# First attention: softmax sums on GpSimd, reciprocals on ScalarE as exp(-ln), gate products among the transposes, value folds behind the key folds

## What was changed

The sum of 8 exponentials per token and head moves from a VectorE reduction to three GpSimd additions (8 to 4, 4 to 2, 2 to 1); the reciprocal moves to ScalarE as the exponential of the negated logarithm, behind the weight split of the same step. `total` has 2 buffers in place of 4. GpSimd's list per batch becomes sum, weight split, multiply. The gate products of a batch (tokens times gate, 8 columns each) move from the scoring loop into the loop that turns the tokens and behind it; two of the four ballast matmuls per batch go from the third batch on, and six are added behind that loop. The value projections come directly behind the key projections, ahead of the query fold; the value fold comes ahead of the first score, and the turning of the folded values one step earlier.

```diff
@@ -134,12 +134,14 @@
     gate, gate_scale, bo_share = sb("gate", [P, E0]), sb("gate_scale", [P, NT]), sb("bo_share", [P, 1])
     wide = [P, TT * H0, CH]
     s = [x[:].rearrange("p t (h c) -> p (t h) c", c=CH) for x in xn]
-    peak, total = ring("peak", RING, wide[:2]), ring("total", RING, wide[:2])
+    peak, total = ring("peak", RING, wide[:2]), ring("total", 2, wide[:2])
+    log_total = sb("log_total", wide[:2])
+    by_four, by_two = sb("by_four", wide[:2] + [4])[:], sb("by_two", wide[:2] + [2])[:]
     attnT = [x[:].rearrange("p t d -> p (t d)") for x in (p.Y, p.x4)]
     own_xn, mask_b = p.x4T[:].rearrange("p (t d) -> p t d", t=TT), sb("mask_b", [P, T], BF16)
     S = {k: p.sem(f"front_{k}") for k in (
 ...
-        "qk_folded", "vo_folded", "qk", "voT", "vo_turned", "vo", "scored", "shifted", "exped", "inverted", "divided", "attn_turned", "attnT", "out",
+        "qk_folded", "vo_folded", "qk", "voT", "vo_turned", "vo", "scored", "shifted", "exped", "totaled", "inverted", "divided", "attn_turned", "attnT", "out",
         "added", "own_var", "own_guess", "own_normed", "own_turned", "own_high", "var2", "guess2", "dve", "act", "gated")}
     x_loaded = [p.sem(f"x_loaded{b}") for b in range(B)]
     fold = latent_operands(p)
@@ -177,11 +179,24 @@
             g.tensor_copy(p.ident_b[:, :], p.ident[:, :])
             g.tensor_copy(mask_b[:, :], p.chunk_mask[:, :]).then_inc(S["masks"], 1)
+            def divide(b):
+
+                pool.wait_ge(S["inverted"], b + 1)
+                g.tensor_tensor(s[b % RING], s[b % RING], total[b % 2][:, :].unsqueeze(2).to_broadcast(wide), ALU.mult).then_inc(S["divided"], 1)
+
+            def add_up(b):
+
+                pool.wait_ge(S["exped"], b + 1)
+                terms = s[b % RING]
+                for i, (width, out) in enumerate(((4, by_four), (2, by_two), (1, total[b % 2][:].unsqueeze(2)))):
+                    g.tensor_tensor(out, terms[:, :, 0:width], terms[:, :, width:2 * width], ALU.add).then_inc(S["totaled"], 1)
+                    pool.wait_ge(S["totaled"], 3 * b + i + 1)
+                    terms = out
+
             for b in range(B):
-                r = b % RING
-                pool.wait_ge(S["inverted"], b + 1)
-                g.tensor_tensor(s[r], s[r], total[r][:, :].unsqueeze(2).to_broadcast(wide), ALU.mult).then_inc(S["divided"], 1)
+                add_up(b)
                 p.split["low"](pool, b)
+                divide(b)
                 if b % 2 and b // 2 < fold["swaps"]:
                     fold["swap"](pool, b // 2)
             pool.wait_ge(S["added"], OWN + 1)
@@ -201,6 +216,7 @@
             def gate_products(b):
+                pe.wait_ge(S["copied"], b + 1)
                 if b == 0:
                     pe.wait_ge(S["gate_ready"], 1)
                 for t in range(TT):
@@ -215,7 +231,13 @@
                 for t in range(TT):
                     last = nc.tensor.transpose(bank[TURN[b % len(TURN)]][:, t * P:(t + 1) * P], x[:, t, :], p.ident[:, :])
                 last.then_inc(S["turned"], 1)
-                p.keep_running(bank[VALUES], 4)
+                p.keep_running(bank[VALUES], 4 if b < GROUP else 2)
+                if b % GROUP == GROUP - 1 and b >= 2 * GROUP - 1:
+                    for turned in range(b - 2 * GROUP + 1, b - GROUP + 1):
+                        gate_products(turned)
+            for b in range(B - GROUP, B):
+                gate_products(b)
+            p.keep_running(bank[VALUES], 6)
             pe.wait_ge(p.weights_loaded, 16 * len(p.weights_a))
             quarter = lambda banks, j: bank[banks[j // 4]][:, j % 4 * P:j % 4 * P + P]
@@ -227,12 +249,12 @@
             pe.wait_ge(S["averaged"], 1)
             summaries("wk", KEYS)
+            summaries("wv", VALUES)
             pe.wait_ge(S["wq_folded"], 1)
             pe.wait_ge(S["placed"], 1)
             for j in range(PAIRS):
                 last = nc.tensor.matmul(quarter(QK, j), w["wqT"][:, j, :], w["kbd"][:, j, :], start=True, stop=True)
             last.then_inc(S["qk_folded"], 1)
-            summaries("wv", VALUES)
             def fold_values():
                 pe.wait_ge(S["placed"], 2)
@@ -252,7 +274,6 @@
                 for t in range(TT):
                     last = nc.tensor.matmul(o[:, t * P:(t + 1) * P], tokens(b, t), qk[:, b, :], start=False, stop=(t == TT - 1))
                 last.then_inc(S["scored"], 1)
-                gate_products(b)
             def turn_values():
@@ -286,12 +307,11 @@
                     last = nc.tensor.matmul(bank[OUT[b % 2]][:, t * P:(t + 1) * P], tokens, vo[:, b, :], start=True, stop=True)
                 last.then_inc(S["out"], 1)
+            fold_values()
             for n in range(B + DEEP):
                 if n < B:
                     score(n)
                 if n == 1:
-                    fold_values()
-                if n == 2:
                     turn_values()
                 if n >= DEEP:
                     attend(n - DEEP)
@@ -364,13 +384,12 @@
                     last = a(vo[:, 4 * n:4 * n + 4, :], bank[VO_TURN[n]][:, :].rearrange("p (b d) -> p b d", b=4), ACT.Copy)
                 last.then_inc(S["vo"], 1)
+            take_values_back()
             for n in range(B + DEEP):
                 if n < B:
                     act.wait_ge(S["shifted"], n + 1)
                     a(s[n % RING], s[n % RING], ACT.Exp, scale=HD0 ** -0.5).then_inc(S["exped"], 1)
                 if n == 1:
-                    take_values_back()
-                if n == 2:
                     take_values()
                 b = n - DEEP + 1
                 if 0 <= b < B:
@@ -380,6 +399,9 @@
                     a(attnT[b % 2][:, :], bank[ATTN][:, :], ACT.Copy).then_inc(S["attnT"], 1)
                 if n < B:
                     p.split["high"](act, n)
+                    act.wait_ge(S["totaled"], 3 * (n + 1))
+                    c.link(a(log_total[:, :], total[n % 2][:, :], ACT.Ln))
+                    a(total[n % 2][:, :], log_total[:, :], ACT.Exp, scale=-1.0).then_inc(S["inverted"], 1)
                 if n == DEEP:
                     guess(own_ln, slice(0, TT), S["own_var"], 1, S["own_guess"])
                 if n == B - 1:
@@ -470,6 +492,7 @@
                 last.then_inc(S["placed"], 1)
             place(0, bank[KEYS], w["bk"], kbd4)
+            place(1, bank[VALUES], w["bv"], vbd4)
             dve.wait_ge(S["qk_folded"], 1)
             v.tensor_copy(qk_by_pair[:, :, 4:8, :], by_batch(QK[1])).then_inc(S["qk"], 1)
@@ -482,13 +505,6 @@
                     dve.wait_ge(S["attn_turned"], b - RING + 1)
                 v.tensor_tensor(s[r], o, peak[r][:, :].unsqueeze(2).to_broadcast(wide), ALU.subtract).then_inc(S["shifted"], 1)
-            def invert(b):
-
-                r = b % RING
-                dve.wait_ge(S["exped"], b + 1)
-                c.link(v.tensor_reduce(total[r][:, :], s[r], AX, ALU.add))
-                v.reciprocal(total[r][:, :], total[r][:, :]).then_inc(S["inverted"], 1)
-
             def add(b):
                 tile = p.X[:, b * TT:(b + 1) * TT, :]
@@ -500,10 +516,6 @@
             for n in range(B + DEEP):
                 if n < B:
                     shift(n)
-                if n == 0:
-                    place(1, bank[VALUES], w["bv"], vbd4)
-                if 1 <= n <= B:
-                    invert(n - 1)
                 if n >= DEEP:
                     add(n - DEEP)
                 if n == DEEP:
```

## The program it belongs to

```python
summary = means_of_chunks_of_64(layernorm(x))          # 8 summaries a batch
q = (x_ln @ Wq + bq)   # 16 heads of 64
k = (summary @ Wk + bk); v = (summary @ Wv + bv)
scores = einsum('bhtd,bhcd->bhtc', q, k) * scale       # 8 scores a token and head
attn = softmax(where(allowed, scores, -inf), axis=-1)
x = x + (einsum('bhtc,bhcd->bhtd', attn, v) merged @ Wo + bo)
logits = layernorm(x) @ gate_W.T                       # feeds the Sinkhorn plan, 20 iterations
```

## The kernel as it stood

| | before |
|---|---|
| median of 3 runs | 337.79 us (337.57 to 340.7) |
| span of the profiled execution | 336.9 us on its slowest core (cores 330.5 to 336.9) |
| PE busy | 268.4 us (80%) |
| DVE busy | 223.4 us (66%) |
| ACT busy | 127.7 us (38%) |
| POOL busy | 65.8 us (20%) |
| the loop over the batches | about 44 us to 96 us of the span |

### Profiler output for the unedited kernel

How to read it: one execution, slowest core, us unless ns; L and a number is a source line. 1 busy time by engine, 2 the same in 40 slices (tenths; PEclk the granted TensorE clock), 3 DMA queues, 4 the chain that set the end, 5 groups by cost and what they waited for, 6 DMA issues and landing times. The chain is left out here.

```text
span 336.9 us, 4277 instructions; the slowest of 8 cores (330.5 to 336.9 us)
## 1 busy us (share of the span) xinstructions
PE 268.4 (80%) x1413; PEld 178.0 (53%) x1413; DVE 223.4 (66%) x616; ACT 127.7 (38%) x242; POOL 65.8 (20%) x74
## 2 busy tenths in 40 slices
PE   8876898999966667878799999675887998976840
PEld 3343798988743434545457664343554555433440
DVE  2677244799983998989878654594896562035751
ACT  1298016444521324343453223220125457714310
POOL 2100006245700570000000000057432211100200
PEclk9999678999999699999999999997897999979795
DMA  6988994000000000000000000047667000000001
GB/s 181 316 168 228 252 330 169 2 0 3 0 0 1 0 2 1 0 0 0 2 0 2 0 2 0 1 105 162 140 158 173 17 2 4 1 2 0 0 1 37
DMA packets 15547, 20.74 MB, mean 62 GB/s; under 512 B 3584, under 2 KB 9744, under 8 KB 15520
## 3 DMA queue, kind: packets, MB, share of 16 engines
q1 hardware_dynamic: 14160, 18.98, 21.2%
q10 hardware_dynamic: 1360, 1.45, 1.8%
HBM read 13.80 MB, written 0.26 MB: 42 GB/s over the span
## 5 line engine op out<-in xcount | busy, mean ns | idle before, releaser
L90 PE MATMUL bank<-ballast 128*128 128x512 bf16 x146 | 37.9, 413 | 1.4 <-POOL ballast L173 1.4
L807 PE MATMUL bank<-XT_high,own_w_high 128*128 128x512 f32 x64 | 35.3, 552 | 3.2 <-PEq L157 3.2
L869 ACT ACTIVATE own_ffn_silu<-bank 128x512 f32<-128x512 f32 x32 | 18.7, 597 | 44.7 <-PE bank L807 44.7
L1330 DVE TENSOR_REDUCE own_la_latent_peak<-bank 128x1 f32<-128x512 f32 (+3 forms) x44 | 26.8, 637 | 12.0 <-PE bank L1177 11.5
L817 PE MATMUL bank<-own_ffn_product,own_w_raw 128*128 128x512 f32 x64 | 33.8, 614 | 0.1
L1289 ACT ACTIVATE own_la_prob<-bank 128x512 f32<-128x512 f32 (+1 forms) x44 | 23.2, 559 | 16.2 <-PE bank L1199 10.5
L930 DVE TENSOR_TENSOR own_ffn_product<-own_ffn_silu,bank 128x512 f32<-128x512 f32 x32 | 21.7, 682 | 11.4 <-DVE XB L917 5.7
L1174 PE MATMUL bank<-own_la_stack 96*128 96x512 f32 (+3 forms) x64 | 21.0, 403 | 7.3 <-DMA own_la_stack<-own_la_parts 5.5
L90 PEld LDWEIGHTS bank<-ballast 128*128 128x128 bf16 x146 | 15.2, 106 | 20.0 <-issue 6.9
L807 PE MATMUL bank<-XT_high,own_w_low 128*128 128x512 f32 x64 | 25.7, 401 | 0.0
L807 PE MATMUL bank<-XT_low,own_w_high 128*128 128x512 f32 x64 | 25.5, 399 | 0.0
(11 more groups left out here) (322 smaller groups left out, 580.1 us busy)
## 6 DMA issues: line engine op xcount, KB each, us to landing
own_w_raw<-in_ffn_w SPq DMA_DIRECT2D x8, 768.0 KB, 15.9
own_la_stack<-own_la_parts SPq DMA_DIRECT2D x20, 128.0 KB, 2.6
own_la_stack<-Z SPq DMA_DIRECT2D x20, 128.0 KB, 2.4
X<-in_x SPq DMA_DIRECT2D x8, 256.0 KB, 6.8
w_wqT<-in_wqT SPq DMA_DIRECT2D x1, 512.0 KB, 7.0
w_wk<-in_wk SPq DMA_DIRECT2D x1, 512.0 KB, 5.9
w_wv<-in_wv SPq DMA_DIRECT2D x1, 512.0 KB, 7.3
w_wo<-in_wo SPq DMA_DIRECT2D x1, 512.0 KB, 7.8
```

The source lines that it names most:

```text
L90: self.nc.tensor.matmul(bank[:, :], self.ballast[:, 0:P], self.ballast[:, :], start=True, stop=True)
L807: last = nc.tensor.matmul(o[:, :], matrix[of_weight][:, e, c * P:(c + 1) * P], p.XT_parts[of_token][:, :], start=(i == 0), stop=(i == len( ...
L869: a(silu[n % 2][:, :], bank[n % PAIRS_UP * 2][:, :], ACT.Silu).then_inc(S["silued"], 1)
L1330: v.tensor_reduce(peak[:, heads[0]:heads[0] + n, t], bank[banks[j % len(banks)]][:, 0:n * nk].rearrange("p (h k) -> p h k", h=n), AX, ALU. ...
```

## On the chip

Run time went up by 2.4%.

The changed kernel took 346.27 us (median of 4 runs, 344.35 to 361.95) against 337.79 us before: 1.0243 times the time, 95% interval 1.0189 to 1.0297. It is slower by 2.4%; faster by 1.3% had been forecast.

A forecast was written before the change was run, and what follows sets the result against it. GpSimd was taken to become the first attention's limit, 8 x 4.0 plus some 3.5 us, 35.5 us. The stage ends 5 us earlier, less 0.5 us for a late first score: 4.5 us gained, 333.3 us, range 329.0 to 338.5.

The forecast's parts named there:

- The limit in the loop and its gain: First attention: GpSimd becomes the limit at about 4.0 us a batch, 35.5 us in all; the stage ends 5 us earlier.
- The price of GpSimd's three short additions: GpSimd, per batch: additions of 256, 128 and 64 elements take 0.73, 0.46 and 0.33 us, about 1.5 us.
- Who earns the loop's gain: First attention: VectorE sheds 1.23 us per batch, and most of its 4.92 us wait for the fourth batch's scores goes; not added.
- 0.5 us for a late first score: Ahead of the first score: value fold (2 to 4 us) and six ballast matmuls before the key sums cost 0.5 us.
- Fewer pauses on TensorE may pay for these with a higher clock: TensorE: fewer pauses may raise its clock, offsetting the value fold and six ballast matmuls; no size of its own.
- The rest of the kernel "only moves": Behind the first attention: the tail from last multiply to expert stage stays, the rest only shifts in time; no gain or loss.
- The strongest rival named: GpSimd: short strided additions cost about 1 us each, period 5.5 us, kernel about 345 us; slower by over 1% given 0.11.

## Afterwards

### Why the prediction was wrong

The main cause of the 2.4% is the turning part, the change to the stretch in which TensorE turns the tokens: gate products for eight batches, ahead of the key sums, together with half the ballast matmuls taken from batches three to eight. That part alone on the kernel before gave 1.0235 times the time (1.0205 to 1.0265) against 1.0243 for the whole change; the change without it gave 0.9953 (0.9896 to 1.0009; over all its runs a median of 340.49 us against 338.07). So the rest of the change, which was to bring the gain, brought none that these runs can show.

How it costs. With two of four ballast matmuls per batch removed and the gate products left in the scoring loop, TensorE's granted clock fell while tokens were turned, on all eight cores where none did before; on six of them the fall came at 26 to 31 us, behind the removed matmuls, and on two at 18.5 and 19.4 us, ahead of them. Alone that is harmless (0.9964 times the time), since TensorE has slack there and the falls last 3.5 or 7 us. With the gate products in the same stretch TensorE has none: on three of eight cores of the profiled execution it stays at half clock for 27 us, through transposes, gate products, both summary projections and the query fold. On the slowest core the gate products of four batches that stand directly ahead of the key sums take 6.83 us (3.63 us on the fastest core, at 2.4 GHz), the six ballast matmuls behind them 2.72 us, and the key sums start at 44.2 us, where the slowest core had them at 33.7 us before. With all four ballast matmuls kept and the gate products left in the new place the kernel took 339.0 us (four runs, 333.1 to 342.1), 7 us less, for more TensorE work, and no core's clock fell between 22 and 34 us. The chip's time is that of the slowest core, so three cores of eight are enough. That both are needed is shown; why the clock falls, and why it comes back after 3.5 us in one case and 27 us in the other, is not.

Point by point:

- **The limit in the loop and its gain: right in size.** Forecast was that GpSimd needs 35.5 us for its work and becomes the limit, and that the stage ends 5 us earlier. On core 0 GpSimd's first sum starts at 48.0 us and its last multiply ends at 83.7, 35.7 us, with one wait of 1.1 us between; the loop takes 45.1 us in place of 49.3. The period that it was set against, "every 4.5 us or so", was read too low: the eight sums before start over 35.8 us, 5.1 us apart, or 4.4 us without the one wait of 4.92 us.
- **The price of GpSimd's three short additions: right.** Estimated 0.73, 0.46 and 0.33 us, measured 0.73, 0.40 and 0.29. Duration min/median/max and starts, core 0 of the changed kernel, first the widest, then the narrowest:

```profile
L192 POOL TENSOR_TENSOR front_by_four<-front_xn x8: 719/728/734, 48.0 to 79.7; 128x256 f32<-128x256 f32 x8
```

```profile
L192 POOL TENSOR_TENSOR front_total<-front_by_two x8: 291/291/293, 49.3 to 81.0; 128x64 f32<-128x64 f32 x8
```

- **Who earns the loop's gain: half right.** Two sources were named, VectorE's 1.23 us per batch for sum and reciprocal, and its wait of 4.92 us for the fourth batch's scores behind the value folds; they were not added, and neither was priced alone. The sums and reciprocals moved alone took 0.8 us from the loop and nothing from the kernel (1.0015, 0.998 to 1.005), and that wait grew to 6.3 us (5.04 us on the same core before); about 3 us more came only with the value folds ahead of the scores.
- **The step that failed: what stands ahead of the first score.** The prediction allowed "0.5 us for a late first score" against the value fold and the six ballast matmuls, and took the 0.96 us of gate products per batch from TensorE without a term for the place where they land. They are not gone: eight batches of them, 7.7 us at full clock, stand ahead of the key sums, four batches of them directly ahead (3.63 us at 2.4 GHz, 6.83 us at 1.2 GHz), in a stretch where the key sums are the next thing that everything waits for. The key sums start 2.2 us later on the best core (36.5 after 34.3) and 10.5 us later from slowest to slowest, and the first peak comes 10.8 us later there (57.4 after 46.6). The two things that the 0.5 us stood for were not the loss: with both kept and only the gate products back in the scoring loop, the first peak came at 42.0 to 43.4 us, ahead of the 43.8 to 47.3 us of before.
- **"Fewer pauses on TensorE may pay for these with a higher clock": the reverse.** From 27 to 34 us on core 4 TensorE was busy 4.26 of 7 us before at a clock of 1.00, and 7.00 of 7 after at 0.50. A part of that is the half clock itself, at which the same work keeps TensorE busy longer. But the fall at 27 us came behind a stretch, 20 to 27 us, with no less busy time than before (5.66 of 7 us after 5.58).
- **The rest of the kernel "only moves": right here.** From the logits to the end all cores took 238.2 to 241.0 us, 237.5 to 241.6 us before.
- **The strongest rival named was the wrong one.** It blamed GpSimd's additions, which cost what was estimated. The slower result, 346.27 us, is near the 345 us named there by chance: it came from a part of the diff that got one clause.

The Trainium skill (TensorE: Matmul & The Clock Gate, section "What's actually happening") says that TensorE's default is the throttled clock and that sustained activity releases it. By that rule a TensorE that the trace shows busy without a pause should be at the upper level. The measurement differs: on core 4 of the changed kernel 27 us of unbroken busy time at 1.2 GHz.

### What to carry to other kernels

Work moved off a loop has to be priced where it lands: an in-order engine puts it ahead of whatever follows in its list, and there the question is what the other engines wait for next, not whether the engine had idle time. Filler matmuls are not spare time to be traded one for one against real work of the same busy time; when they are changed, read the granted clock on every core, since the slowest of eight sets the result. And give every moved block of a diff its own term in the sum, above all those that seem free.

### What the runs showed of the hardware

Busy share in the trace did not tell the clock. Before, all eight cores held 1.00 from 20 to 34 us, with TensorE busy 5.58 and then 4.26 of 7 us on core 4. In the changed kernel the same core was busy 5.66 of 7 us from 20 to 27 us, with fewer ballast matmuls and with gate products among them, and then fell to 0.50. With fewer ballast matmuls and the gate products left in the scoring loop, the clock fell on all eight cores at some point between 18 and 31 us. Once down, the clock came back after about 3.5 us in about half of the cases in the seven traces, but stretches of 7, 10, 13.5, 17 and 27 us at half clock were seen too, those of 17 and 27 us with TensorE busy throughout on the cores shown here. All of these lengths but 17 us occur within the one profiled execution of the changed kernel.

A short VectorE operation slowed when GpSimd worked beside it: the same four 128x128 operations with per-partition scalars (duration ns min/median/max), first before, with GpSimd idle, then in the changed kernel, with GpSimd's three additions and then its weight split beside them. Both are core 0.

```profile
L514 DVE TENSOR_SCALAR x4T<-X,ln_mv,own_ln_rstd x4: 339/340/346, 69.3 to 70.1; 128x128 f32<-128x128 f32 x4
```

```profile
L526 DVE TENSOR_SCALAR x4T<-X,ln_mv,own_ln_rstd x4: 448/636/1416, 66.3 to 67.7; 128x128 f32<-128x128 f32 x4
```

The longest, 1416 ns, starts at 67.74 us and ends 0.08 us behind GpSimd's weight split (67.81 us, 1.26 us long); its longest on the seven other cores was 1415 to 1421 ns. The Trainium skill (SBUF — State Buffer, section "SBUF: two separate sides") says that VectorE, in operations that use both of its ports, and GpSimd share a port pair as an exclusive lock, held for a whole instruction, with the other engine blocked. These durations agree with that; it was not tested by itself, and it cost about 1.8 us of VectorE time once on this core (2.9 us for the four in place of 1.1), in a loop that was still 4 us shorter.
